# Chunked norms, a wider comparison and a third list buffer in a four-layer decoder on one core

## The edit

**Norms.** The mean matrix in the first product is replaced by `centre`, the identity less 1/128, so the product is already the centred chunk, in PSUM. ACT squares it from PSUM, DVE copies it into `lnT`. The squares of one chunk are summed as soon as that chunk is squared, over 64 equal columns instead of one (`sums`, in turn `ps[6]` and `ps[7]`), ACT takes the root of the chunk's four columns, DVE the reciprocal. The spreading copy on DVE goes; PE reads the column of `r` with stride zero as the stationary operand (`spread`, in turn `ps[4]` and `ps[5]`). PE's list becomes C0 C1 S0 C2 S1 P0 C3 S2 P1 S3 P2 P3 (C the centring product, S the sum, P the spreading product), ACT's Q0 Q1 R0 Q2 R1 Q3 R2 R3 (Q square, R root). `RootMean` follows the same manner with PE's list S0 S1 S2 P0 S3 P1 P2 P3. All twelve `Norm` stages and `RootMean` change.

**Second feed-forward part.** One comparison covers 2048 columns, one accumulated sum, and a copy to the token number instead of an addition. `B` gets a third buffer, so SP waits for the pair three before. The weight column is now written by ACT in two halves, after the copy of the turned rows; POOL's two small instructions go, and so does POOL's wait for the gather of pair n-2 ahead of the gather of pair n. `places_pe` moves ahead of `shared_down_pe(0)` and of the shared parts 4 and 5.

The diff, cut to its core:

```
-                       ("lt4", 128, 16), ("lt8", 128, 64), ("lt16", 128, 256), ...
+                       ("lt4", 128, 16), ("lt8", 128, 64), ("centre", 128, 128), ...
+    c["centre"] = np.eye(128) - 1 / 128
...
     def pe(self, e):
         for c in range(NC):
+            self.centre_pe(e, c)
+            if c > 0:
+                self.sums_pe(e, c - 1)
+            if c > 1:
+                self.spread_pe(e, c - 2)
+        self.sums_pe(e, NC - 1)
+        self.spread_pe(e, NC - 2)
+        self.spread_pe(e, NC - 1)
+
+    def sums_pe(self, e, c):
+        k, t = self.k, self.tag
+        e.wait_ge(*k.made_a[t, "square", c])
+        e.wait_ge(*k.made_a[t, "deviation", c - 2])
+        for i in range(4):
+            ins = e.matmul(self.sums[c][:, 64 * i:64 * i + 64], self.sq[:, tile(4 * c + i)], k.cst("mean")[:, 0:64])
+        ins.then_inc(*k.summed.up((t, "variance", c)))
+
+    def spread_pe(self, e, c):
+        k, t = self.k, self.tag
+        e.wait_ge(*k.made_v[t, "root", c])
+        e.wait_ge(*k.made_v[t, "normed", c - 2])
+        for i in range(4):
+            ins = e.matmul(self.spread[c][:, tile(i)], view(self.r[:, 4 * c + i:4 * c + i + 1], [0, 128]), k.cst("id"))
+        ins.then_inc(*k.summed.up((t, "spread", c)))
+
+    def act(self, e):
+        for c in range(NC):
+            self.square_act(e, c)
+            if c:
+                self.root_act(e, c - 1, "eps5")
+        self.root_act(e, NC - 1, "eps5")
...
+    def root_act(self, e, c, eps):
+        k, t = self.k, self.tag
+        e.wait_ge(*k.summed[t, "variance", c])
+        e.activation(self.r[:, 4 * c:4 * c + 4], view(self.sums[c], [64, 4]), ACT.Sqrt, bias=k.cst(eps)
+                     ).then_inc(*k.made_a.up((t, "deviation", c)))
+
+    def dve(self, e):
         k, t = self.k, self.tag
         for c in range(NC):
+            e.wait_ge(*k.made_a[t, "square", c])
+            e.copy(k.lnT[:, ch(c)], k.ps[c][:, :]).then_inc(*k.made_v.up((t, "centred", c)))
+            if c > 0:
+                self.root_dve(e, c - 1)
+            if c > 1:
+                self.norm_dve(e, c - 2)
+        self.norm_dve(e, NC - 2)
+        self.root_dve(e, NC - 1)
+        self.norm_dve(e, NC - 1)
...
+        self.tmp = A.get(1024)
+        self.B = [x.bitcast(BF16) for x in (self.inverse[:, 0:1024], self.inverse[:, 1024:2048], self.tmp)]
...
         for i in range(4):
             self.shared_up_pe(e, i)
+        r.places_pe(e)
         self.shared_down_pe(e, 0)
         for i in range(4, 6):
             self.shared_up_pe(e, i)
-        r.places_pe(e)
...
+                e.wait_ge(*k.made_v[t, "output parts", p - 4])
+                for h in range(2):
+                    r = slice(64 * h, 64 * h + 64)
+                    x = 128 + 2 * p + h
+                    e.activation(self.w[p % 4][r, :], self.G[p % 4][r, x:x + 1], ACT.Copy).then_inc(*k.made_a.up((t, "weight", p, h)))
...
+        e.match(R(self.C[p % 5]), self.B[p % 3], k.cst("place"), self.code, self.acc[p % 4]).then_inc(*k.made_v.up((t, "matched", p)))
...
-                e.tt(self.at[n % 4], a[:, 0:1], a[:, 1:2], ALU.add).then_inc(*k.made_v.up((t, "token", n)))
+                e.copy(self.at[n % 4], self.acc[n % 4]).then_inc(*k.made_v.up((t, "token", n)))
...
-            if self.due(n - 2):
-                p = n - 2
-                g, w = self.G[p % 4], self.w[p % 4]
-                e.wait_ge(*self.fetched[p % 4][p])
-                e.wait_ge(*k.made_v[t, "output parts", p - 4])
-                e.tt(self.ww[p % 4], g[:, 128 + 2 * p:130 + 2 * p], k.cst("either"), ALU.mult).then_inc(*k.made_g.up((t, "half weight", p)))
-                e.wait_ge(*k.made_g[t, "half weight", p])
-                e.tt(w, self.ww[p % 4][:, 0:1], self.ww[p % 4][:, 1:2], ALU.add).then_inc(*k.made_g.up((t, "weight", p)))
...
         for p in range(self.N):
-            if p > 1:
-                e.wait_ge(*k.made_v[t, "matched", p - 2, 1])
+            e.wait_ge(*k.made_v[t, "matched", p - 3])
             for h in range(2):
+                e.dma_start(self.B[p % 3][64 * h:64 * h + 64, :], bass.AP(self.pos.tensor, (2 * p + h) * T, [[0, 64], [1, T]])
+                            ).then_inc(*self.spread[p % 3].up(p if h else (p, 0)))
```

More of the change, by code:

```diff
@@ L87, in constants @@
     c["corr"] = co.reshape(128, 256)
-    for n in (4, 8, 16):
+    for n in (4, 8):
         k = np.arange(n)
@@ L593, in roots_dve, with buffers @@
[L593 to L600, removed]
+        self.buffers(A.get(T), A.get(16))
+    def buffers(self, sq, r):
+        ps = self.k.ps
+        self.sq, self.r = sq, r
+        self.spread, self.sums = Slots([ps[4], ps[5]]), Slots([ps[6], ps[7]])
+        for c in range(NC):
+            self.spread.take(c)
+            self.sums.take(c)
@@ L604, in dve, with root_dve, norm_dve @@
         for c in range(NC):
[L605 to L610, removed]
+            e.wait_ge(*k.made_a[t, "square", c])
[7 more added lines that the diff above has]
+        self.norm_dve(e, NC - 1)
+    def root_dve(self, e, c):
+        k, t = self.k, self.tag
+        r = self.r[:, 4 * c:4 * c + 4]
+        e.wait_ge(*k.made_a[t, "deviation", c])
+        e.reciprocal(r, r).then_inc(*k.made_v.up((t, "root", c)))
+    def norm_dve(self, e, c):
+        k, t = self.k, self.tag
+        e.wait_ge(*k.summed[t, "spread", c])
+        e.wait_ge(*k.made_v[t, "centred", c])
+        e.tt(k.lnT[:, ch(c)], k.lnT[:, ch(c)], self.spread[c][:, :], ALU.mult).then_inc(*k.made_v.up((t, "normed", c)))
 class RootMean(Norm):
@@ L617, in __init__, with square_act, norm_dve @@
         Stage.__init__(self, tag)
[L618 removed]
+        self.k, self.hT = k, hT
+        self.buffers(sq, r)
     def pe(self, e):
[L621 to L623 removed]
+        for c in range(NC):
+            self.sums_pe(e, c)
+            if c > 1:
+                self.spread_pe(e, c - 2)
+        self.spread_pe(e, NC - 2)
+        self.spread_pe(e, NC - 1)
+    def act(self, e):
+        for c in range(NC):
+            self.square_act(e, c)
+            if c > 1:
+                self.root_act(e, c - 2, "eps6")
+        self.root_act(e, NC - 2, "eps6")
+        self.root_act(e, NC - 1, "eps6")
+    def dve(self, e):
+        for c in range(NC):
+            self.root_dve(e, c)
+            if c:
+                self.norm_dve(e, c - 1)
+        self.norm_dve(e, NC - 1)
+    def square_act(self, e, c):
         k, t = self.k, self.tag
[L625 to L629 removed]
+        e.activation(self.sq[:, ch(c)], k.lnT[:, ch(c)], ACT.Square).then_inc(*k.made_a.up((t, "square", c)))
+    def norm_dve(self, e, c):
         k, t = self.k, self.tag
[L631 to L635 removed]
+        e.wait_ge(*k.summed[t, "spread", c])
+        e.stt(self.hT[:, ch(c)], k.lnT[:, ch(c)], k.wt(0, "rms"), self.spread[c][:, :], ALU.mult, ALU.mult
+              ).then_inc(*k.made_v.up((t, "normed", c)))
 class Cross(Stage):
@@ L2719, in __init__ @@
         self.coded = Each(k, "coded", ("in", "inverse"))
-        self.spread = [k.event(f"places{i}", 16) for i in range(2)]
+        self.spread = [k.event(f"places{i}", 16) for i in range(3)]
         self.fetched = [k.event(f"fetched{i}", 16) for i in range(4)]
```

67 lines of the change are left out of this document (17 added, 50 removed).

## What the kernel has to compute

```
def _layernorm(x, axis=-1, eps=1e-05):
    m = jnp.mean(x, axis=axis, keepdims=True)
    v = jnp.var(x, axis=axis, keepdims=True)
    return (x - m) / jnp.sqrt(v + eps)
...
x = x + _L0_attn_ref(_layernorm(x), ...)
x = x + _L0_xattn_ref(ctx_1024, _layernorm(x), ...)
x = x + _L0_ffn_ref(_layernorm(x), ...)
... (layers 1, 2 and 3 likewise)
```

## Where the time went without the edit

| | |
|---|---|
| median of 3 runs | 3156.63 us (3143.51 to 3161.05) |
| the profiled execution's own time | 3160.24 us |
| its span, first to last instruction | 3158.4 us |
| mean granted TensorE clock in it | 0.916 of full |
| PE busy in it | 2763.7 us (88%) |

### One profiled run, no edit

How to read it: one execution, slowest core, us unless ns; L and a number is a source line. 1 busy time by engine, 2 the same in 40 slices (tenths; PEclk the granted TensorE clock), 3 DMA queues, 4 the chain that set the end, 5 groups by cost and what they waited for, 6 DMA issues and landing times. The chain is left out here.

```text
span 3158.4 us, 39502 instructions
## 1 busy us (share of the span) xinstructions
PE 2763.7 (88%) x15392; PEld 1562.1 (49%) x15392; DVE 1644.6 (52%) x3016; ACT 1162.8 (37%) x2373; POOL 1160.3 (37%) x1101
## 2 busy tenths in 40 slices
PE   6999998889979998577788888899978999997889
PEld 3444454656644444245556556556533333334556
DVE  3444444523347761158677778412256766765623
ACT  1233232322316670032155556234433334332422
POOL 2322311165531100047454444058713443442255
PEclk8899998899979997889888999799979999998999
DMA  2000001021100002026322222211000000001032
GB/s 91 1 1 1 1 1 70 1 68 40 54 38 1 1 1 85 14 69 167 97 69 71 61 58 55 93 41 54 14 0 1 1 0 1 1 1 45 1 122 107
DMA packets 32605, 126.25 MB, mean 40 GB/s; under 512 B 9249, under 2 KB 12066, under 8 KB 25858
## 3 DMA queue, kind: packets, MB, share of 16 engines
q1 hardware_dynamic: 30882, 120.58, 11.7%
q0 software_dynamic: 1536, 3.15, 0.4%
HBM read 105.82 MB, written 16.78 MB: 39 GB/s over the span
## 5 line engine op out<-in xcount | busy, mean ns | idle before, releaser
L306 PE MATMUL ps<-parts 128*128 128x512 f32 (+7 forms) x5400 | 1210.6, 439 | 89.1 <-DVE fw_sb L336 39.4
L306 PEld LDWEIGHTS ps<-parts 128*128 128x128 f32 (+3 forms) x5400 | 651.7, 191 | 621.2 <-issue 338.3
L316 ACT ACTIVATE work<-ps 128x512 f32<-128x512 f32 (+6 forms) x898 | 487.1, 569 | 878.9 <-PE ps L306 772.4
L320 POOL TENSOR_TENSOR work<-work 128x512 f32<-128x512 f32 (+1 forms) x404 | 500.7, 1241 | 609.7 <-ACT work L316 389.4
L336 DVE TENSOR_REDUCE fw_sb<-ps 128x2 f32<-128x1024 f32 (+3 forms) x384 | 415.1, 1086 | 276.8 <-PE ps L306 275.7
L306 PE MATMUL ps<-work,fw_sb 128*128 128x512 f32 (+1 forms) x832 | 383.9, 557 | 18.0 <-POOL work L320 15.7
L306 PE MATMUL ps<-work 128*32 128x256 f32 (+5 forms) x2396 | 366.7, 422 | 35.7 <-DMA work<-work 27.3
L316 ACT ACTIVATE fw_sb<-ps 128x512 f32<-128x512 f32 (+5 forms) x394 | 204.6, 536 | 314.1 <-PE ps L306 271.7
L320 DVE TENSOR_TENSOR work<-work,ps 128x512 f32<-128x512 f32 (+1 forms) x204 | 127.0, 622 | 275.0 <-POOL work L320 270.5
L310 PE MATMUL ps<-wc_sb,fw_sb 128*128 128x128 f32 x1128 | 208.1, 298 | 36.5 <-DVE work L357 11.7
L306 PEld LDWEIGHTS ps<-work 128*32 128x32 f32 (+2 forms) x2396 | 139.9, 138 | 196.1 <-issue 133.4
(11 more groups left out here) (142 smaller groups left out, 3142.5 us busy)
## 6 DMA issues: line engine op xcount, KB each, us to landing
work<-scr_w SPq DMA_DIRECT2D x32, 1024.0 KB, 4.7
work<-scr_places SPq DMA_DIRECT2D x64, 256.0 KB, 3.9
work<-scr_sk SPq DMA_DIRECT2D x64, 128.0 KB, 2.6
scr_sp<-wr_sb SPq DMA_DIRECT2D x64, 128.0 KB, 2.2
fw_sb<-in_f SPq DMA_DIRECT2D x1, 6528.0 KB, 18.0
fw_sb<-in_f SPq DMA_DIRECT2D x1, 5376.0 KB, 15.6
fw_sb<-in_f SPq DMA_DIRECT2D x1, 4608.0 KB, 17.9
work<-scr_w SPq DMA_DIRECT2D x8, 512.0 KB, 6.4
```

The source lines that it names most:

```text
L306: return self.e.matmul(o, l, r, start=start, stop=stop) if self.e else Unwritten()
L316: return self.e.activation(o, i, f, bias=bias, scale=scale)
L320: return self.e.tensor_tensor(o, a, b, op) if self.e else Unwritten()
```

## Forecast, written ahead of the run

No engine bounds a norm, a chain of waits does; two list buffers set the loop's pace. Norms with RootMean 21, loop 9 and `places_pe` 1 make 31 us less: 3156.6 - 31 = 3126, range 3104 to 3152.

## Timing with the edit

Run time went down by 1.0%.

The changed kernel takes 3125.83 us (median of five runs, 3117.65 to 3130.99) against 3156.63: 0.9898 of before, 95% interval 0.9875 to 0.9922, 31 us less. 3126 was forecast. Its profiled execution took 3117.65, the fastest of the five, so it flatters the total by 8 us. I read stages in it, not its span. Lines of the code have moved on by one: L307 is the product, L317 the activation, L321 the multiplication, L349 the comparison, L355 the gather, L311 the turn, L358 the reciprocal.

A forecast was written before the change was run, and what follows sets the result against it.

The forecast's parts named there:

- The walk: Norms: a full-clock norm timed engine by engine, last multiplication ending at 13.2 us and the next stage starting at 13.3.
- From here PE is the chain: Norms: after Q3 ends at 7.4 us, PE's S2, P1, S3, P2, each 0.9, set the time.
- with the load hidden 12.3: Norms: lower bound of 12.3 us instead of 13.3 if the table load were off the path.
- rival (4): Norms: table loads at each alternation of square and root, 18.4 us a norm, total 3183; chance 0.03.
- rival (3): Norms: clock falls despite 64 columns; total 3144, or 3188 if low to the end; chances 0.08 and 0.05.
- the same walk ends at 9.5 against 12.97: RootMean: the norm's step-by-step timing without centring products or table load gives 9.5 us, 3.5 less.
- three-interval chain: Loop: comparison to gather 2.83, gather 4.50, turn to freed buffer 2.97; 10.3 us per three comparisons, pace 3.43.
- The second wait behind the one that the third buffer takes away: Loop: the turn waits for its gather till about the same time as the list wait, 1517.69 against 1517.48.
- The saving in the comparison: Loop: one comparison of 2048 columns saves about 0.13 us, so DVE's own pace is 3.0.
- twelve cost 41 more: Norms: if the clock stays low to the end, 18.7 us a norm, twelve cost 41 more, total 3188; chance 0.05.
- Rival (1): Loop: gets down to DVE's pace as the gather lands at once, 22 us gained instead of 9, total 3113; chance 0.12.
- (2): Loop: gains nothing because three spreads in flight crowd the gather to 5.4 us, total 3135; chance 0.13.

The follow-up runs named there:

- after: The changed kernel as described under The change, measured against the kernel before it: 3125.83 us, ratio 0.9898.
- early_table: Changed kernel with ACT taking a constant's root before each norm's wait, and RootMean's sums over 128 columns; not timed, norms 163.7 us, RootMean 9.32.
- one_column: Changed kernel with squares summed over one column instead of 64 in the norms and RootMean; ratio 0.9913 to the kernel before.
- sparse_only: Changed second feed-forward part with the norms and constants of the kernel before; ratio 0.9963 to the kernel before.
- two_buffers: Changed kernel with two list buffers instead of three, still one comparison; ratio 0.9909 to the kernel before.
- half_lists: Changed kernel moving only the first 1024 columns of each list, the rest of the buffers zero; not timed, loop 101.0 us.
- hold_bulk: Changed kernel with the third list held until the first gather landed and the 1 MB reload until the last; ratio 0.9909 to the kernel before.
- lists_behind: Changed kernel with chunk 3's reciprocal first, the reload held, and each list held until the gather three pairs earlier landed; ratio 0.9884 to the kernel before.
- root3_first: Changed kernel with the reciprocal of chunk 3 ahead of the multiplication of chunk 2 on DVE; ratio 0.9871 to the kernel before.

## Looking back

### Why the prediction was right, step by step

**The norms: right, a little more than forecast.** Forecast 185.3 to 167.7; measured 161.2 in after and 163.9 on the mean of the seven runs with its norms in DVE's order of after and 64 columns. The walk held to within 0.35 us: Q0's end at 1.82 (1.9), Q1's at 2.62 (2.7), R0's at 4.19 (4.3), Q3's at 7.17 (7.4), P2 read at 10.14 (10.3), the last multiplication's end at 12.86 (13.2). "From here PE is the chain" is what the trace shows. Two reasons were wrong without hurting the sum. The table load was put on the path, worth 1.0 ("with the load hidden 12.3"); early_table shows 0. And the clock's staying was argued from the 64 columns; one_column shows that a norm beginning at full clock keeps it without them. There is one load per norm and none more, 34 in the launch before and after, so rival (4) was out. By the rule that stood beside it (the Trainium skill, ScalarE: Activation LUTs, "Table sets: the hidden batching unit") a load comes where the set changes; square and root behave as one set here, and the trace agrees with the rule so read.

How much of a warm norm's 1.6 us (14.55 to 12.95) comes from the new order, and how much from the clock, no run separates. An estimate from the rows: had the clock held in the norm of before, its first multiplication would have come 1.20 after the first spreading product, as behind P3 in after (587.95 to 589.15), and not 2.12, and the other three 0.89 apart. 596.43 + 1.20 + 3 x 0.89 + 0.69 is 600.99, where the norm ended its work at 602.63: 1.64 less, the whole gain. So by this estimate the chunked order, with its hole ahead of P3, is no shorter than the old one at full clock; it gains because the clock stays. The price in rival (3), 14.8 to 15 a norm with the clock falling, says the same. Why the clock stays is open: one_column rules the width out for these norms, and the pause of 1.11 us ahead of the spreading products, behind which it was at 0.50, went together with the row of one-column passes.

**`RootMean`: the mis-sized term.** Forecast 3.5 less, measured 0.4, or up to 2.0, since the old `RootMean` took 14.60 in sparse_only. The step was "the same walk ends at 9.5 against 12.97", which carried the clock of a norm over to a stage that has no centring products. At 1.00 the walk does end at 9.3; with 64 columns the clock is at 0.50 for about half of the stage (0.73 on the mean).

**The loop: right in its mechanism and nearly in size.** The three-interval chain was forecast at 10.3 and measured at 10.43, the landing at 4.50 and 4.6, the pace at 3.43 and 3.49 from the fourth comparison on. The second wait behind the one that the third buffer takes away was named, and two_buffers with half_lists show both. The saving in the comparison was too small: 0.13 rested on 1.07 ns a column, for which no row was shown, and two of 1.285 against one of 2.35 save 0.22. What was left out is the start, which costs 2 us. The first gather is slow there (5.05 to 6.38 in the runs with three buffers and no list held), and where hold_bulk and lists_behind keep lists away from it it lands after 4.29 and 4.14; but with two buffers it took 6.83 in two_buffers and 3.69 in before, so what makes it slow is not settled. In five runs with the changed loop it is 106.4 to 109.6, mean 108.3, against 115.7 and 116.6: 8 less, forecast 9.

**`places_pe` earlier: about as said.** The stretch ahead of the first comparison is 46.5 to 49.1 in these five, on the mean 2.6 less than the 50.5 and 50.7 of before; forecast 1, between 2 more and 4 less. Part of that is the clock: over all runs with the new order the stretch goes from 46.4 at a mean clock of 1.00 to 50.9 at 0.89. The seven at 0.96 or 0.97 have a mean of 48.5, about 2 less than before, which had 0.96. No run moves `places_pe` alone.

**The sum.** 21.8 in the norms (185.6 to 163.9 on the means), 0.4 in `RootMean` (1.2 with sparse_only's), 10.2 in the second feed-forward part: 32 to 33, against 31 forecast and 31 measured. The lost 2 to 3 of `RootMean` were made up by the norms, so that the median came out at the forecast 3126 is in part luck. In a rival's price, "twelve cost 41 more" should be 39 (12 x 18.7 less 185.3); nothing hangs on it. Rival (1), the loop at DVE's pace, did not come, nor did (2); what separates them from the forecast is the gather's landing, 4.6 us, where the prediction had placed the question.

### What to carry to other kernels

Price the old order at the clock of the new one too, or what the clock gives passes for what the order gives. Write the walk of a stage down engine by engine before pricing a table load or a reciprocal: the load cost nothing, one gap in one engine's list counted, and moving one instruction across it gave half as much again as the whole rewrite of the norms. When a wait is removed, look for the wait that ends next beside it, and close the ring around both; here it gave the pace to within 2%. A stage that depends on two transfers must not be judged from one pair of profiles: the part that looked worth 4 us was worth 10.

### What the runs showed of the hardware

The granted clock in `RootMean` went with the width of its sums at the same number of passes: one column 0.63 and 13.91 us (one execution), 64 columns 0.73 and 12.58, 128 columns 1.00 and 9.3. It is not the width alone: behind the shorter norm of root3_first 64 columns had 0.84 and 10.95. At 1.00 a 64-column pass and a 128-column pass take about the same (40 passes of both kinds in 4.63 us in root3_first, 0.112 apart in the median for either), so the wider sum costs nothing there.

From the start of an indirect gather of 128 rows to the turn that waits for it are 3.5 us with half the lists' bytes beside it, 3.5 to 3.9 for the last gather with the reload held back, 4.3 to 4.6 in the median of a loop with whole lists, and 4.7 to 6.5 for the last gather beside the reload of 1 MB.
